# A power of -0.5 moved from GpSimd to ScalarE, as exp(-0.5 ln x), in an mLSTM attention and mixture-of-experts kernel

## The diff under test

GpSimd's power is left out. In its place ScalarE takes a logarithm and an exponential with scale -0.5 of the same 128x16 tile, in a step `scales(b)` with ticks of its own, and signals a new semaphore `scale_ok`, for which GpSimd waits. GpSimd keeps the two products behind it.

```diff
-              norms=[61, 77, 115, 143, 178, 212, 247, 279], x2_cols=[80, 98, 135, 167, 205, 236, 266, 301],
+              norms=[61, 77, 115, 143, 178, 212, 247, 279],
+              scales=[62, 79, 117, 147, 179, 213, 253, 283], x2_cols=[80, 98, 135, 167, 205, 236, 266, 301],
...
-        rs_ok = sem("rs_ok")
+        rs_ok, scale_ok = sem("rs_ok"), sem("scale_ok")
...
                 r = b % 2
-                pool.wait_ge(hvar_ok, b + 1)
-                link(pool.tensor_tensor(hst[:, r, 4, :], hst[:, r, 3, :], half[:, :], ALU.pow))
+                pool.wait_ge(scale_ok, b + 1)
                 link(pool.tensor_tensor(ht[:, r], U[:, r, :, 0:DH], bc(hst[:, r, 4, :], DH), ALU.mult))
...
+            def scales(b):
+
+                r = b % 2
+                act.wait_ge(hvar_ok, b + 1)
+                link(act.activation(hst[:, r, 4, :], hst[:, r, 3, :], ACT.Ln))
+                act.activation(hst[:, r, 4, :], hst[:, r, 4, :], ACT.Exp, scale=-0.5).then_inc(scale_ok, 1)
...
                 for b in due(t, ACT_AT["norms"]):
                     norms(b)
+                for b in due(t, ACT_AT["scales"]):
+                    scales(b)
                 for n in due(t, ACT_AT["decays"]):
                     decays(n, 0)
```

## The computation

```python
C = qk * D
normalizer = jnp.maximum(jnp.abs(C.sum(-1, keepdims=True)), jnp.exp(-max_log_D))
h = jnp.einsum('bhst,bhtd->bhsd', C / (normalizer + EPS), vh)
mu = h.mean(-1, keepdims=True)
var = ((h - mu) ** 2).mean(-1, keepdims=True)
hn = (h - mu) * jax.lax.rsqrt(var + EPS)          # head norm: the power in question
...
x = x + hn * ln_scale
h1, h2 = layernorm(x) @ fc1.T, layernorm(x) @ fc2.T
y = (silu(h1) * h2) @ proj.T                      # silu is computed with a tanh
```

## The kernel as it stood

| What | Before |
|---|---|
| time, median of 3 | 259.02 us |
| the profiled execution: its own time | 259.09 us |
| its span, first to last instruction | 257.3 us |
| mean granted TensorE clock | 0.894 |
| TensorE busy with matmuls | 228.1 us (89%) |
| VectorE busy | 155.6 us (60%) |
| ScalarE busy | 121.5 us (47%) |
| GpSimd busy | 115.6 us (45%) |
| chain that ended last: `up` matmuls (L1008), `down` matmuls (L1027) | 32%, 24% |
| the same chain: GpSimd's power (L368) | 1% |
| GpSimd's power (L368), 8 times | 23.7 us busy |
| the two VectorE operations of an expert slot (L778, L779), each | 422 ns, 410 ns |

### Profiler output for the unedited kernel

The page is one execution under the profiler, slowest core; times in us unless marked ns, Lnnn a source line. Parts: engine busy times, 40 slices in busy tenths (PEclk is TensorE's granted clock), DMA queues, the critical chain, the costliest instruction groups (busy, mean ns, idle before and its releaser), DMA issues.

```text
span 257.3 us, 5047 instructions
## 1 busy us (share of the span) xinstructions
PE 228.1 (89%) x1830; PEld 182.8 (71%) x1830; DVE 155.6 (60%) x407; ACT 121.5 (47%) x331; POOL 115.6 (45%) x150
## 2 busy tenths in 40 slices
PE   2899858481499999999999999999999999999995
PEld 1788746351268688887868788877788888778884
DVE  3849973868786655644793546378466358434332
ACT  1230592966377745434386438257643223451220
POOL 6829790849302734772520478211815741013331
PEclk9995555555569999999999999999999999999999
DMA  6995981340022102002202040001000000100001
GB/s 190 340 348 224 344 329 46 130 162 1 0 84 82 64 21 84 1 3 82 82 3 81 3 124 3 1 3 41 3 0 0 3 3 3 41 0 4 0 0 41
DMA packets 11624, 19.10 MB, mean 74 GB/s; under 512 B 1472, under 2 KB 5056, under 8 KB 11472
## 3 DMA queue, kind: packets, MB, share of 16 engines
q1 hardware_dynamic: 10880, 18.28, 20.6%
q10 hardware_dynamic: 720, 0.51, 0.7%
HBM read 17.67 MB, written 1.11 MB: 73 GB/s over the span
## 4 chain that ended last, share of the span: by engine, by line
PE 77%; DVE 9%; ACT 5%; POOL 2%; issue 2%; DMA 2%; ACTq 1%; DVEq 0%; POOLq 0%
PE pU L1008 32%; PE pD L1027 24%; PE pQ L928 6%; PE pT L886 3%; PE pO L944 3%; DVE Z L676 2%; DMA bias_sb<-bias_g 2%; ACT Z L458 2%; DVE up L617 2%; PE pT L991 1%; POOL hst L368 1%; ACT up L530 1%; PE pU L874 1%; PE pU L871 1%; PE pM L954 1%
## 5 line engine op out<-in xcount | busy, mean ns | idle before, releaser
L1008 PE MATMUL pU<-x2T,up 128*128 128x256 f16 x792 | 98.9, 275 | 0.8 <-DVE h_ff L786 0.7
L1008 PEld LDWEIGHTS pU<-x2T,up 128*128 128x128 f16 x792 | 76.4, 99 | 19.6 <-issue 3.6
L1027 PE MATMUL pD<-w_dn,h_ff 128*128 128x256 f32 (+1 forms) x272 | 71.5, 387 | 0.0
L388 POOL TENSOR_TENSOR h_ff<-p_ff,q_ff 128x256 f32<-128x256 f32 x44 | 32.4, 739 | 77.0 <-DVE p_ff L779 77.0
L539 ACT ACTIVATE s_ff<-pU,unscale 128x256 f32<-128x256 f32 (+1 forms) x68 | 31.9, 471 | 65.8 <-PE pU L1008 65.8
L1027 PEld LDWEIGHTS pD<-w_dn,h_ff 128*128 128x128 f32 (+1 forms) x272 | 46.5, 190 | 7.4 <-issue 2.8
L368 POOL TENSOR_TENSOR hst<-hst,half 128x16 f32<-128x16 f32 x8 | 23.7, 2966 | 39.6 <-DVE hst L695 39.2
L458 ACT ACTIVATE Z<-Z,a_tm 128x128 f32<-128x128 f32 x128 | 39.2, 390 | 0.0
L778 DVE TENSOR_TENSOR q_ff<-pU,w_up 128x256 f32<-128x256 f32 x44 | 18.6, 422 | 33.9 <-ACT s_ff L539 32.2
L928 PE MATMUL pQ<-qk,kT 32*128 32x128 f32 x256 | 24.1, 340 | 5.4 <-DVE Z L676 5.4
L928 PEld LDWEIGHTS pQ<-qk,kT 32*128 32x128 f32 x256 | 20.4, 237 | 9.1 <-DVE Z L676 6.3
(11 more groups left out here) (121 smaller groups left out, 236.3 us busy)
## 6 DMA issues: line engine op xcount, KB each, us to landing
Z<-m_rows SPq DMA_DIRECT2D x16, 512.0 KB, 3.8
w_up<-up SPq DMA_DIRECT2D x3, 768.0 KB, 9.3
w_up<-up SPq DMA_DIRECT2D x3, 512.0 KB, 6.4
w_dn<-down SPq DMA_DIRECT2D x1, 1408.0 KB, 11.1
x_sb<-x SPq DMA_DIRECT2D x8, 128.0 KB, 4.0
out<-ctx_sb SPq DMA_DIRECT2D x8, 128.0 KB, 1.8
ctx_sb<-ctx_in SPq DMA_DIRECT2D x6, 128.0 KB, 4.1
w_dn<-down SPq DMA_DIRECT2D x1, 768.0 KB, 8.5
```

Of the source, the lines that this page charges most:

```text
L388: pool.tensor_tensor(h_ff[:, n % 4], p_ff[:, n % 2], q_ff[:, n % 2], ALU.mult).then_inc(he_ok, 1)
L1008: last = pe.matmul(pU[n % 2][:, w * TOK:(w + 1) * TOK], up16[:, c, a, w, kk, :], x2T[:, g % 2, part_x, kk, :], start=(kk == 0 and i == 0), ...
L1027: last = pe.matmul(pD[:, b * E:(b + 1) * E], h_ff[f2, n % 4, b * S:(b + 1) * S], w_dn[f2, c, :], start=(b == 0 and c in (0, NC_SH)), stop= ...
```

## Forecast, written ahead of the run

TensorE was taken to set the end from about 77 us on, at 2.17 us of matmuls a slot. Losses of 7.6 us, less 0.6 taken back by later gaps, gave 259.0 + 7.0 = 266.0 us, range 261.5 to 271.5.

## Measured

New time over old: 1.041, so slower.

The changed kernel is slower: 1.041 times the time before, with a 95% interval of 1.034 to 1.049, so 10.7 us (8.9 to 12.6) on 259.02. Its runs took 268.97, 270.92, 273.42 and 274.95 us beside 258.79 to 259.61 us before; the ratio leaves out the two longest, which are over 1.5% above the fastest, and the median of all four is 272.17 us. From the shortest to the longest, their mean granted TensorE clocks were 0.891, 0.886, 0.868 and 0.862. The profiled execution is the one of 268.97 us.

A forecast was written before the change was run, and what follows sets the result against it.

The forecast's parts named there:

- 12 loads of 1.28 us: ScalarE, batches 2 to 7: logarithm between tanhs costs a table load there and one back, 15.4 us of ScalarE.
- A block of 3.2 us for each batch: ScalarE, one batch: two loads of 1.28 us, two operations of 0.23 us and some 0.15 us of hand-over.
- ScalarE may lag 1.6 us: Main loop: bank wanted again after 3.03 us, tanh and two VectorE products take about 1.4 us; 1.6 us slack.
- Batches 2, 3 and 5: Blocks sharing slots with heads or decays on ScalarE: losses of about 3.2, 2.5 and 1.2 us.
- The other three together 0.7: Loads at the remaining batches with loads, 4, 6 and 7: together a loss of 0.7 us.
- Nothing counted for the early part: Second batch's norm: at most 0.6 us gained, about as much lost by a delayed column copy, so nothing counted.
- Sum: Whole kernel: 7.6 us lost in all, later gaps may take back 0.6, so 259.0 + 7.0 = 266.0 us.

The follow-up runs named there:

- the loads alone: Kernel before, GpSimd's power kept, plus an unread logarithm and exponential of a constant column on ScalarE at the change's ticks: 266.93 us, median of four runs.

## Looking back

### Why the prediction was right in direction and range, and where it missed

The main cause of the slowdown is the table loads on ScalarE, at two of the six batches that have them. With the logarithm replaced by a copy, and so no extra load but the same operations and waits, the kernel was 0.7% slower than before and not 4.1%. With the power of batches 2 and 6 alone put back on GpSimd, and the other eight loads left in, it was 0.9% slower: 2.4 us of the 10.7.

- **That the logarithm and the tanh evict each other's table, 12 loads of 1.28 us: right.** The trace has exactly 12 new ones of 1283 ns, and ScalarE's busy time rose by 18.3 us, 15.4 us of them loads. That exponential and tanh live in one set and a logarithm needs another is also what the Trainium skill says, in "ScalarE: Activation LUTs", section "Table sets: the hidden batching unit", and the trace agrees: before, a single load ahead of the first tanh served all later tanhs and exponentials.
- **A block of 3.2 us for each batch: right in size.** At batch 2 it took 2.95 us (83.58 to 86.53); at batch 6 it took 3.8 us, since ScalarE also waited 0.9 us for the variance. The same page, in "What ACT_TABLE_LOAD costs", adds a drain of about 1380 ns to every switch, 2.66 us in all. The trace differs here: the load starts 0.02 us behind the operation ahead of it and the logarithm 1.29 us after the load's start, and the measurement decides.
- **That ScalarE may lag 1.6 us, so a block right behind a tanh is hidden and one beside other ScalarE work isn't: right in kind at five batches, with sizes too high.** Batches 4 and 7 were to be nearly free and lost 0.0 and 0.5 us. Batches 2, 3 and 5 were forecast at 3.2, 2.5 and 1.2 us and lost 2.4, 1.3 and 0.3 us; at batch 3 TensorE stood idle 1.2 us for VectorE's work on attention scores.
- **"The other three together 0.7" (batches 4, 6 and 7): the step that failed.** Batch 6 alone lost 4.6 us in the profiled execution. The slack was worked out for the tanh and its PSUM banks only. Behind this block in ScalarE's list stood copies of spread expert weights, for which TensorE waits sooner: it stood idle 1.1 us for one. With the same pair of loads two ticks later, behind the next tanh and the first two of those copies, the batch lost 1.0 us, at full clock. At batch 2 it was the copy of the routing weights, and TensorE idled 2.4 us.
- **The clock was left out of the sum, and that is the larger part of what batch 6 lost.** After the idle time there TensorE was granted 0.57 of its clock for 7 us, which took 3.2 of the 4.6 us. With batch 6 put back on GpSimd the fall came after batch 2's idle time, that batch lost 7.3 us where 2.4 us had been lost at full clock, and the kernel took 1.046 of the time before, no less than with all six. Every profiled execution that had loads at batch 2 had one such fall; neither that without the logarithm nor that with batches 2 and 6 on GpSimd had one after 80 us. The four executions of the changed kernel, from 269.0 to 275.0 us, had the lower a mean granted clock the longer they took, 0.891 down to 0.862. "TensorE: Matmul & The Clock Gate" in the Trainium skill describes, in "HAM oscillation — how this bites in real kernels", a matmul kernel whose waits let the clock fall again and again; the trace agrees that a fall follows waiting, but shows one after 80 us in each of the four executions with loads at batch 2.
- **Nothing counted for the early part: wrong by about 1 us.** Only the power of batch 1 was looked at, and there the account was nearly right: the norm is ready sooner, and from its variance to the first tanh 0.3 us are gained. The loss is at batch 0. There GpSimd's products start 3.5 us sooner, beside VectorE's weight products, and five of these took 4.79 us beside GpSimd's two products and mask for 3.13 us beside the power; TensorE waits for the work behind them. From the variance of batch 0 to that of batch 1 it took 14.12 us for 12.46 us before, and 12.45 us with the 12 loads added but the power kept. With batches 0 and 1 alone on ScalarE, where there is no extra load, the kernel was 0.4% slower (1.0 us, 0.4 to 1.6).
- **Sum.** Forecast were 7.0 us and a range to 271.5 us; the ratio of 1.041 gives 269.7 us. That the range held is in part luck: the estimates of batches 2, 3 and 5, too high by 2.9 us together, stood in for part of the 4.6 us of batch 6. Two of the four executions, 273.4 and 275.0 us, lie above the range.

Still open is what decides after which idle time the clock falls: the changed kernel and the one without batch 6 idled alike at batch 2 (2.3 to 2.4 us), and one was granted full clock there and the other half. Nor is it known what sets how long the lower clock lasts: about 7 us after batch 6 in the changed kernel, about 14 us after batch 2 with the loads alone.

### What to carry to other kernels

Before a function moves to ScalarE, look at which functions are used around its place and count a load there and a load back; then look in that engine's list for what stands behind the pair and when each piece is next wanted, not the main loop's tanh only. Here a pair that held ScalarE for 2.9 us was free behind a tanh (batch 4). Ahead of a copy that TensorE needed at once, it cost 2.4 us at full clock and 4.6 to 7.3 us where the idle time was followed by the lower clock. Time taken off an engine that isn't the bottleneck brings its next work forward, beside other work: ask what that slows. Here it cost 1.7 us at batch 0.

### What the runs showed of the hardware that was not expected

- Of two executions with the same idle time of TensorE (2.3 of 5 us at 85 to 90 us), one kept the full clock and one was granted 0.50 for the next 5 us. Kernels with such idle times scatter: 262.1 to 270.3 us with the loads alone (four runs, mean granted clock 0.894 down to 0.873) and 264.0 to 269.8 us with batch 6 two ticks later (four runs, 0.909 down to 0.879, each longer run at a lower clock), beside 257.4 to 259.0 us of nine runs of the kernel before on the same chip.
- Five of VectorE's products of two tiles in SBUF (128x512) took 3.13 us beside GpSimd's power of a 128x16 tile, which lasted 3.34 us there, and 4.79 us beside GpSimd's products and mask of larger tiles. The Trainium skill, in "SBUF — State Buffer", section "SBUF: two separate sides", has it that a VectorE operation with two SBUF inputs and a GpSimd operation that reads SBUF exclude each other for the whole instruction. The lengthening beside the large tiles agrees. The power doesn't: five such products ran while it did, and the measurement decides.
